# The softmax over the hash buckets in two groups of three tiles instead of tile by tile

## What was changed

The six tiles are worked in two groups of three. A group's logits fill 768 columns over two banks, and the maximum, subtraction, exponential, sum, reciprocal and division are each one instruction for a group. Two beats (two dense steps) come before the group's maximum, and the third between its six transposes and the product with the values. The second group's logits are issued after the first group's transposes have been copied out. The maxima and sums move to the space of an array that is free by then, and the counts of six semaphores go from six to two.

```diff
@@ -416,10 +416,11 @@
         rpt4 = sb("rpt4", [C, 4, M_LSH])
         kbd = sb("kbd", [C + 1, HEADS, M_LSH])
         vbd = sb("vbd", [P, 2, C])
-        lp = prob[:, 0:HEADS * M_LSH].rearrange("p (h m) -> p h m", m=M_LSH)
-        lpt = probt[:, 0:2 * P].rearrange("p (g t) -> p g t", g=2)
+        lp = prob.rearrange("p (h m) -> p h m", m=M_LSH)
+        lpt = probt.rearrange("p (g t) -> p g t", t=P)
         lqt = kt[0:C + 1, 0, :]
-        lmx = sb("lmx", [P, 3, HEADS])
+        lmx = rots[:, 0:NT // 2, :, :].rearrange("p t i j -> p (t i j)")[:, 0:3 * HT * HEADS].rearrange(
+            "p (k h) -> p k h", k=3)
         hidden = pp
         hexp = pp
         gl = sb("gl", [P, NT, EXPERTS])
...
@@ -1090,12 +1091,14 @@
                              ).then_inc(rpt_ready, 1)
                 beat("l4")
                 beat("l5")
-                for t in range(NT):
-                    beat(f"m{t}")
-                    act.wait_ge(lmax_ready, at(lmax_ready, b, t + 1))
+                for g in range(2):
+                    beat(f"m{3 * g}")
+                    beat(f"m{3 * g + 1}")
+                    act.wait_ge(lmax_ready, at(lmax_ready, b, g + 1))
                     a.activation(lp, lp, ACT.Exp).then_inc(lexp_ready, 1)
-                    act.wait_ge(lp_turned, at(lp_turned, b, t + 1))
-                    a.activation(probt[:, 0:2 * P], bank(0, 2 * P), ACT.Copy).then_inc(lpt_ready, 1)
+                    act.wait_ge(lp_turned, at(lp_turned, b, g + 1))
+                    a.activation(probt, bank(0, NP_), ACT.Copy).then_inc(lpt_ready, 1)
+                    beat(f"m{3 * g + 2}")
 
             def mlp(b, beat):
                 beat("n0")
@@ -1410,24 +1413,29 @@
                 need(kbd_ready, after(kbd_ready, b), b)
                 need(lqt_ready, after(lqt_ready, b), b)
 
-                def logits(t):
-                    if t >= 2:
-                        need(lmax_ready, at(lmax_ready, b, t - 1), b)
-                    mm(bank(1 + t % 2, HEADS * M_LSH), lqt[:, t * P:(t + 1) * P],
-                       kbd[:, :, :].rearrange("c h m -> c (h m)"), start=True, stop=True).then_inc(logit_done, 1)
+                def logits(g):
+                    for k in range(HT):
+                        t = g * HT + k
+                        last = mm(bank(1, HEADS * M_LSH, P, k * HEADS * M_LSH), lqt[:, t * P:(t + 1) * P],
+                                  kbd[:, :, :].rearrange("c h m -> c (h m)"), start=True, stop=True)
+                    last.then_inc(logit_done, 1)
 
                 logits(0)
-                for t in range(NT):
-                    beat(f"m{t}")
-                    if t + 1 < NT:
-                        logits(t + 1)
-                    need(lexp_ready, at(lexp_ready, b, t + 1), b)
-                    for g in range(2):
-                        last = turned(bank(0, P, P, g * P), prob[:, g * P:(g + 1) * P], ident[:, :])
+                for g in range(2):
+                    beat(f"m{3 * g}")
+                    beat(f"m{3 * g + 1}")
+                    need(lexp_ready, at(lexp_ready, b, g + 1), b)
+                    for k in range(2 * HT):
+                        last = turned(bank(0, P, P, k * P), prob[:, k * P:(k + 1) * P], ident[:, :])
                     last.then_inc(lp_turned, 1)
-                    need(lpt_ready, at(lpt_ready, b, t + 1), b)
-                    for g in range(2):
-                        last = mm(bank(SUMB, C, P, t * C), lpt[:, g, :], vbd[:, g, :], start=(g == 0), stop=(g == 1))
+                    beat(f"m{3 * g + 2}")
+                    need(lpt_ready, at(lpt_ready, b, g + 1), b)
+                    if g == 0:
+                        logits(1)
+                    for k in range(HT):
+                        o = bank(SUMB, C, P, (g * HT + k) * C)
+                        for r in range(2):
+                            last = mm(o, lpt[:, 2 * k + r, :], vbd[:, r, :], start=(r == 0), stop=(r == 1))
                     last.then_inc(lo_done, 1)
 
             def mlp(b, beat):
@@ -2012,25 +2020,27 @@
                    ).then_inc(kbd_ready, 1)
                 beat("l5")
 
-                for t in range(NT):
-                    beat(f"m{t}")
-                    dve.wait_ge(logit_done, at(logit_done, b, t + 1))
-                    lg = bank(1 + t % 2, HEADS * M_LSH).rearrange("p (h m) -> p h m", m=M_LSH)
+                for g in range(2):
+                    beat(f"m{3 * g}")
+                    beat(f"m{3 * g + 1}")
+                    dve.wait_ge(logit_done, at(logit_done, b, g + 1))
+                    lg = bank(1, NP_).rearrange("p (h m) -> p h m", m=M_LSH)
                     vv.tensor_reduce(lmx[:, 0, :], lg, AX.X, ALU.max).then_inc(vec_c, vc.up())
                     dve.wait_ge(vec_c, vc.now())
-                    if t >= 1:
-                        dve.wait_ge(lp_turned, at(lp_turned, b, t))
-                    TT(lp, lg, lmx[:, 0, :].unsqueeze(2).to_broadcast([P, HEADS, M_LSH]), ALU.subtract
+                    if g >= 1:
+                        dve.wait_ge(lp_turned, at(lp_turned, b, g))
+                    TT(lp, lg, lmx[:, 0, :].unsqueeze(2).to_broadcast([P, HT * HEADS, M_LSH]), ALU.subtract
                        ).then_inc(lmax_ready, 1)
-                    dve.wait_ge(lexp_ready, at(lexp_ready, b, t + 1))
+                    dve.wait_ge(lexp_ready, at(lexp_ready, b, g + 1))
                     vv.tensor_reduce(lmx[:, 1, :], lp, AX.X, ALU.add).then_inc(vec_c, vc.up())
                     dve.wait_ge(vec_c, vc.now())
                     vv.reciprocal(lmx[:, 2, :], lmx[:, 1, :]).then_inc(vec_c, vc.up())
+                    beat(f"m{3 * g + 2}")
                     dve.wait_ge(vec_c, vc.now())
-                    dve.wait_ge(lo_done, at(lo_done, b, t + 1))
-                    TT(tmp[:, t, :].rearrange("p (h d) -> p h d", d=DH_LSH),
-                               bank(SUMB, C, P, t * C).rearrange("p (h d) -> p h d", d=DH_LSH),
-                               lmx[:, 2, :].unsqueeze(2).to_broadcast([P, HEADS, DH_LSH]), ALU.mult).then_inc(vec_c, vc.up())
+                    dve.wait_ge(lo_done, at(lo_done, b, g + 1))
+                    TT(tmp[:, g * HT:(g + 1) * HT, :].rearrange("p t (h d) -> p (t h) d", d=DH_LSH),
+                       bank(SUMB, HT * C, P, g * HT * C).rearrange("p (h d) -> p h d", d=DH_LSH),
+                       lmx[:, 2, :].unsqueeze(2).to_broadcast([P, HT * HEADS, DH_LSH]), ALU.mult).then_inc(vec_c, vc.up())
 
             def mlp(b, beat):
                 beat("n0")
```

More of the change, by code:

```diff
@@ L531, in audio_tower @@
         lqt_ready = sem("lqt_ready", 1)
[L532 to L537, removed]
+        logit_done = sem("logit_done", 2)
+        lmax_ready = sem("lmax_ready", 2)
+        lexp_ready = sem("lexp_ready", 2)
+        lp_turned = sem("lp_turned", 2)
+        lpt_ready = sem("lpt_ready", 2)
+        lo_done = sem("lo_done", 2)
         y2_ready = sem("y2_ready", 1)
@@ L2129 @@
 TILE_STEPS = 150
-STEPS = dict(vec_a=26, vec_t=6 * TILE_STEPS, vec_c=121)
+STEPS = dict(vec_a=26, vec_t=6 * TILE_STEPS, vec_c=105)
 SET_POOL = 32
```

## What the kernel has to compute

```python
rp_x = pooled.reshape(B, N_HASHES * N_BUCKETS, C)          # 32 pooled rows per sample
M = N_HASHES * N_BUCKETS
kv = (rp_x @ kv_w).reshape(B, M, 2, H, Dh).transpose(2, 0, 3, 1, 4)
k, v = (kv[0], kv[1])
attn = jnp.einsum('bhnd,bhmd->bhnm', q, k) * scale          # 8 heads x 32 buckets per token
attn = jnp.where(mask, attn, -jnp.finfo(attn.dtype).max)
attn = jax.nn.softmax(attn, axis=-1)
out = jnp.einsum('bhnm,bhmd->bnhd', attn, v).reshape(B, N, C)
x = x + out
```

## The kernel as it stood

| | before |
|---|---|
| time, median of 3 | 13389.83 us (13384.79 to 13390.67) |
| profiled execution, its time | 13394.15 us |
| its span | 13392.5 us |
| TensorE products busy | 10757.0 us, 80% |
| VectorE busy | 8089.6 us, 60% |
| ScalarE busy | 6117.6 us, 46% |
| chain that ended last | TensorE 58%, VectorE 15%, ScalarE 13%, issue 11%, DMA 2% |
| mean granted clock of TensorE | 0.845 |

### Profiler output for the unedited kernel

One profiled execution on the slowest core, in us unless ns is written; L12 is line 12 of the kernel. 1 busy time (PEld: TensorE's weight loads), 2 busy tenths in 40 slices (PEclk: granted clock), 3 DMA queues, 4 the chain that ended last, 5 costly groups with the idle time before them and its releaser, 6 DMA issues.

```text
span 13392.5 us, 199714 instructions
## 1 busy us (share of the span) xinstructions
PE 10757.0 (80%) x51504; PEld 7043.5 (53%) x51504; DVE 8089.6 (60%) x28967; ACT 6117.6 (46%) x15423; POOL 6336.8 (47%) x6180
## 2 busy tenths in 40 slices
PE   3778787887878878788787878878788787888888
PEld 2445555555545555455555555545455554555555
DVE  7766656566565656656566565665656566565332
ACT  1445444454444444444454444544444454445542
POOL 2575444445444444454554444454455454445520
PEclk7889888898888978888898888988889798888975
DMA  0343333333333333333333333333333333333310
GB/s 21 110 120 94 86 97 86 91 88 93 89 86 96 84 89 95 84 96 86 90 94 87 96 85 92 88 97 87 83 99 89 85 94 85 96 86 110 105 51 6
DMA packets 628347, 1171.11 MB, mean 87 GB/s; under 512 B 224705, under 2 KB 258146, under 8 KB 626090
## 3 DMA queue, kind: packets, MB, share of 16 engines
q1 hardware_dynamic: 430522, 753.93, 19.0%
q0 software_dynamic: 196608, 403.05, 12.1%
HBM read 1133.11 MB, written 23.09 MB: 86 GB/s over the span
## 4 chain that ended last, share of the span: by engine, by line
PE 58%; DVE 15%; ACT 13%; issue 11%; DMA 2%; SPq 1%; POOL 0%; DVEq 0%; ACTq 0%; POOLq 0%
PE ps L1277 14%; PE ps L1344 6%; ACT ring L984 5%; PE ps L1263 4%; PE ps L1265 4%; PE ps L1264 4%; PE ps L1357 3%; PE ps L1240 3%; PE ps L1346 3%; ACT pp L1057 3%; PE ps L1481 3%; PE ps L1467 2%; DVE kv L1850 2%; DMA rank<-rank_scratch 2%; PE ps L1368 2%
## 5 line engine op out<-in xcount | busy, mean ns | idle before, releaser
L890 POOL DMA_INDIRECT ring<-in_kv_rows,row_i x6144 | 6310.8, 1027 | 6521.1 <-DVE kv L1850 4540.8
L992 ACT ACTIVATE share<-ps 128x384 f32<-128x384 f32 (+1 forms) x4096 | 1947.9, 480 | 4376.6 <-PE ps L1265 4363.6
L1277 PE MATMUL ps<-share,chunk 128*128 128x384 f32 (+1 forms) x8192 | 3654.1, 531 | 279.4 <-ACT share L992 276.4
L1277 PEld LDWEIGHTS ps<-share,chunk 128*128 128x128 f32 x8192 | 1614.5, 215 | 686.7 <-issue 371.9
L984 ACT ACTIVATE ring<-ring,row_w 128x128 f32<-128x128 f32 x6144 | 1932.9, 390 | 14.0 <-DMA ring<-in_kv_rows,row_i 14.0
L1932 DVE TENSOR_REDUCE nmax<-ps 128x1 f32<-128x128 f32 (+5 forms) x768 | 477.6, 622 | 1851.4 <-PE ps L1346 1849.2
L1263 PE MATMUL ps<-upper,pair_of 128*128 128x384 f16 (+1 forms) x4096 | 1461.4, 357 | 161.0 <-DVE out_of L1875 160.8
L1850 DVE TENSOR_REDUCE kv<-ring 128x128 f32<-128x2048 f32 x384 | 1405.1, 3659 | 179.0 <-ACT ring L984 179.0
L1264 PE MATMUL ps<-lower,pair_of 128*128 128x384 f16 (+1 forms) x4096 | 1456.3, 356 | 0.0
L1265 PE MATMUL ps<-out_of,barred 128*128 128x384 f16 (+1 forms) x4096 | 1452.3, 355 | 0.0
L1875 DVE TENSOR_TENSOR out_of<-rank,bar 128x716 f16<-128x716 f16 (+1 forms) x2048 | 1077.6, 538 | 546.5 <-DMA rank<-rank_scratch 490.8
(11 more groups left out here) (337 smaller groups left out, 14553.7 us busy)
## 6 DMA issues: line engine op xcount, KB each, us to landing
rank<-rank_scratch SPq DMA_DIRECT2D x2048, 192.0 KB
chunk<-in_kv_chunks SPq DMA_DIRECT2D x1024, 256.0 KB
ring<-in_kv_rows,row_i POOLq DMA_INDIRECT x6144
bar<-bar_scratch SPq DMA_DIRECT2D x256, 48.0 KB
pp<-turn_scratch SPq DMA_DIRECT2D x16, 768.0 KB
kt<-in_w_aug SPq DMA_DIRECT2D x16, 520.0 KB
v<-in_w_t SPq DMA_DIRECT2D x16, 512.0 KB
bar_scratch<-codes SPq DMA_DIRECT2D x96, 64.0 KB
```

What stands on the lines that cost most here:

```text
L890: g.indirect_dma_start(ring[:, slot, r, :], None, kv_rows, bass.IndirectOffsetOnAxis(ap=row_i[:, t, k:k + 1], axis=0)).then_inc(gathered[s ...
L992: a.activation(share[q % 2][:, 0:w], bank(EXPO + q % 2, w), ACT.Exp, scale=1.0 / SCALE).then_inc(share_ready, 1)
L1277: last = mm(bank(ACC, w), chunk[q // GROUP % 2][:, q % GROUP, :], share[q % 2][:, 0:w], start=(c == 0), stop=(c == CHUNKS - 1))
```

## Measured

Run time went down by 1.1%.

The kernel takes 13241.17 us (median of 4, 13228.93 to 13250.35) where the kernel before takes 13390.25 us (13384.79 to 13401.53): a ratio of 0.9887, 95% interval 0.987 to 0.9904, 149 us less.

A forecast was written before the change was run, and what follows sets the result against it. It took TensorE's waits on the VectorE and ScalarE chain as the bound: 15.0 - 7.8 = 7.2 us per sample, about 115 us, less some for rank loads, so 100 us less: 13290 us, 8 in 10 between 13200 and 13365.

The forecast's parts named there:

- TensorE's wait before the transposes: Softmax stage, TensorE idle until the exponential is done: 186.9 us over 96 tile passes, to become 3.9 us per group.
- the chain from maximum to transposes: Maximum, subtraction and exponential of one group of three tiles, ahead of its transposes: about 2.9 us with handoffs.
- VectorE's lateness: VectorE coming late from two beats' planned pieces, about 2 x 0.5 us, now paid at one wait per group.
- the chain of one pass: Maximum, subtraction and exponential of one tile before the change: 1.46 us, of a mean wait of 1.95 us.
- the step between transposes and product: Third dense step of a group, 2.0 us, hides ScalarE's 0.81 us copy, so the second wait is nearly gone.
- the fall of these two waits: TensorE's waits before transposes and values' product fall from 15.0 to 7.8 us per sample, about 115 us in all.
- the matmuls stay as many: TensorE's matmuls in the softmax stage keep their number; no saving was counted for them.
- waits for the rank loads: Some of the 115 us was expected back in these waits, leaving 100 us less.
- the strongest danger: VectorE's bundled pieces hold TensorE some 9 us before each group, its clock falls; near 13440 us; slower had chance 0.10.

## Looking back

### Why the prediction was right, and where its sum was short

The main cause is that the softmax of a sample goes as two round trips through VectorE, ScalarE and TensorE instead of six, each with fewer meetings with the other work. In 15 samples this made the stage of the softmax 144.3 us shorter (924.6 to 780.3 us) and the kernel 149 us faster (13390.25 to 13241.17 us). Runs between the two kernels split it along one path. A dense step is a step of the dense heads of the next sample, worked between the pieces of the softmax.

| step | kernel, median, us | span of the profiled execution, us | its stage of 15 samples, us |
|---|---|---|---|
| before (same chip) | 13391 to 13393 | 13392.5 | 924.6 |
| six passes, but the dense steps bundled ahead of every third | 13336.3 | 13326.2 | 886.1 (-38.5) |
| three tiles made one pass, all steps ahead of it | 13270.7 | 13253.7 | 809.0 (-77.1) |
| third step put between transposes and product (the change) | 13241.2 | 13243.0 | 780.3 (-28.7) |

All three columns give the merging of three passes the largest part (66, 72.5 and 77.1 us). The last row's share is the least certain: 29.5 us by the medians, 10.7 by the spans.

- **That TensorE's wait before the transposes would go from 187 us to about 3.9 us per group.** Right in size: 130.0 us, 4.06 us for each of 32 groups, of which the chain from maximum to transposes is 3.02 us in the mean (2.9 forecast); the 1.0 us that is left fits the 1 us taken for VectorE's lateness. That fit is partly luck. The prediction took 1.46 us, the chain of one pass, for the chain of all, and laid the other 0.5 us of the mean wait to VectorE coming late from the planned pieces of other stages. Over the 96 passes the chain took 2.25 us in the mean (median 1.47), more than the whole wait of 1.95 us: the excess is mostly ScalarE's, which began the exponential 0.83 us after the subtraction in the mean, and 0.03 us after it in the median pass.
- **That the step between transposes and product hides the copy.** Right: the wait for it fell from 53.1 to 0.9 us. With that step alone moved ahead of the group again the stage was 28.7 us longer. But it pays only with the groups: with the tiles left single and each one's step moved there, the kernel took 13411 us, 0.2% more than before, since VectorE's wait for the product rose from 137.5 to 201.8 us.
- **That the saving is the fall of these two waits, 115 us.** The fall is 240.0 - 130.9 = 109 us, but here the sum was short. It read a ring of engines from TensorE's idle time alone, and with "the matmuls stay as many" it put their time at unchanged. They stayed as many, but the product with the values alone went from 81.9 to 48.9 us, and TensorE's busy time in the stage fell by 90 us. Its idle time there fell by only 55 us: some 34 us of new waits for ScalarE's results of other stages and 28 us at the stage's end took back what the two waits gave. On VectorE, which works through one fixed list, the same 144 us are 45.5 us less work (per tile a subtraction of 424 ns, per group one of 958 ns), a term that stood in no sum, and 98.8 us less waiting. Over all 16 samples its wait for the exponential fell from 122.0 to 31.2 us: before, it waited 1.27 us in the mean of 96 passes where the bare exponential takes 0.41 us, because ScalarE still had other work in front in a third of the passes: in 32 of the 96 it began the exponential more than 0.1 us after the subtraction's end, 79 us late in all. After, it waits 0.98 us in the mean of 32 groups, barely more than the exponential's 0.84 us. Its wait for the product fell from 137.5 to 96.9 us.
- **That some of the saving is lost in waits for the rank loads (DMA loads of the dense steps, which VectorE waits for), 15 us.** Right in the stage, where VectorE's waits for these loads rose from 39.1 to 59.9 us, but not in the sum: over the whole span they went from 490.8 to 476.1 us, and the stage, with these waits in it, gained 144.3 us of the span's 149.5 us. The forecast of 100 us fell short of the 149 through the work that no term held, not through this one.
- **That the strongest danger is the clock, falling after waits of some 9 us.** It did not come: the prediction gives no working for the 9 us, the wait was 4.06 us for a group, and the granted clock of the stage rose from 0.81 to 0.86. Nor is the rise what pays. With all steps ahead of the groups the clock stayed at 0.81 in the mean, and the stage was 115.6 us shorter than before. With 12 extra products in each tile's wait, the kernel before ran the stage at 0.84 with TensorE's own work some 40 us less, and took 13396.84 us, the same as without. The Trainium skill, "TensorE: Matmul & The Clock Gate", Part 1, says that activity releases the throttle; the trace agrees, 0.81 to 0.84 by the extra products. What it would be worth at full clock was not tried.
- **What the size of the instructions is worth** stood in no term. With the group's order kept and each instruction cut into three, the kernel took 13258.06 us; the stage was 17.8 us longer. The times' intervals overlap, so this small share rests on the trace.

The 77 us of the merging lie in the chain itself: from maximum to division, six bundled passes add up to 394.7 us in 15 samples and two groups to 311.4 us. Most of this seems to be the round trips' own length: in the last sample, which has no other work, the way from the first maximum to the last division still fell from 23.5 to 19.7 us, and 3.8 x 15 = 57 us is an estimate of that part, from a sample at a lower clock.

What stays open: how the rest splits. The 14 samples with dense steps and key search gained 9.9 us each, the one with dense steps but no key search 5.8, the bare one 3.8 between maximum and division; but these stretches also differ in granted clock (in the mean 0.81 before and 0.85 after in the 14, 0.81 and 0.91 in the one, 0.50 both times in the bare one), and no run took the pieces out of the full samples.

### What to carry to other kernels

Where a stage sends small work around several engines that also carry other work in a fixed order, count the round trips and the meetings, not only the instructions: here three passes made one were worth some 70 us, and the same six passes with fewer meetings 56 us. Make one round trip for several tiles, and then put independent work into the gap that is left; the second without the first can bring nothing. Before crediting a wait on the busiest engine, take the same stretch on each engine of the ring. Work and waiting add up on every one of them, so look at which named waits and which work changed, and test each with a run.

### What the runs showed of the hardware

With extra products in its waits TensorE's own work in a stretch became some 40 us cheaper, at a granted clock of 0.84 instead of 0.81, while the stretch kept its length within 0.6%: 924.6 and 919.0 us.

A sum on VectorE over 128x256 in SBUF took 420 ns and over 128x768 took 953 ns, 2.27 times as long for three times the elements; two points give 533 / 512 = 1.04 ns for an element of a partition and about 153 ns for the instruction itself. The Trainium skill, "VectorE: DVE Perf Modes", in the section on the trn2 errata, says that operations that read SBUF run slower than specified by a fixed cost per instruction and not by a factor; the fixed part in these rows agrees with that, and no run here shows how much of it is beyond the specification.
